# Self-attention taken chunk by chunk: one chunk behind the second cross attention, three inside the tree layer

### Which function is being tuned?

```python
x = x + cross_attention_0(norm(x), ctx)
x = x + selective_scan(norm(x))
x = x + moe_with_residual(norm(x))
x = x + cross_attention_1(norm(x), ctx, mask)     # 16 heads, softmax over 128 keys
x = x + self_attention(norm(x))                   # below
x = x + fff_attention(norm(x))                    # below

def self_attention(h):                            # one head of 128, 64 rows of one sequence
    q, k, v = split(h @ W)
    s = triu(q @ k.T / sqrt(1))                   # then zeros become -9e15
    return softmax(where(s == 0, -9e15, s)) @ v

def fff_attention(h):
    q, k, v = tree_q(h), tree_k(h), tree_v(h)
    return softmax(q @ k.T * 128 ** -0.5) @ v

def tree(h):                                      # 15 nodes, 16 leaves of width 64
    leaf = walk(h @ node_w + node_b)              # four decisions per row
    sel = one_hot(leaf, 16)
    hidden = relu(h @ w1[l] + b1[l]) * sel[l]     # for all 16 leaves
    return sum(hidden[l] @ w2[l]) + sel @ b2
```

### Which lines change?

The barriers around the self-attention go, and so do the runs of idle products there. Rows of three chunks are normalised in the last turn of the second cross attention, and the projections of chunk 0 start there. Behind it come the self-attention of chunk 0, the projections and values of all chunks, and nodes and paths of chunk 0. The dense stage starts on chunk 0 then. The softmax, the outputs, the second normalisation and the tree's decisions of chunks 1 to 3 are single steps on a list `later`; four points of each group (after half of `hidden`, after `hidden`, in the middle of `leaves_out`, behind it) count the steps, for TensorE, VectorE and ScalarE alike. The one-hot rows go to memory by the chunk, ahead of the first group of that chunk. VectorE normalises all tiles of a chunk itself; before, GpSimd did one of four. New buffers of one chunk (`sc0`, `eqz0`, `pd0`, `pdT0`) lie at the end of the pool, and GpSimd fills the mask ahead of the second cross attention's loop. The arithmetic of every row stays.

```diff
-        wqkv = at(0, (384,))
+        sc0, eqz0 = at(23552, (CT, S)), at(23808, (CT, S))
+        pd0, pdT0 = at(24064, (CT, P)), at(24576, (CT, P))
+        wqkv = at(25088, (384,))
+        keep = at(25472, (S,))
...
+        norms = [(k, c) for k in (4, 5) for c in range(CH)]
+
+        def rows_done(k, c):
+
+            return 4 * CH + 3 + norms.index((k, c))
+
+        later = [{}, {0: "exp", 1: "weights", 4: "outputs", 5: "norm5", 6: "rows5", 7: "nodes", 8: "paths"}]
+        for s0 in (10, 20):
+            later.append({s0 + n: step for n, step in enumerate(
+                ("scores", "exp", "weights", "outputs", "norm5", "rows5", "nodes", "paths"))})
...
+            sp.wait_ge(S_("x1_km"), 2 * T)
+            for g2 in range(3 * CH):
+                c = g2 // 3
+                if g2 % 3 == 0:
+                    if c:
+                        rows_out(c)
+
+                    sp.wait_ge(leaf_out[c % 2], 16 * (c // 2 + 1))
+                if g2 >= 2:
+                    sp.wait_ge(S_("lf_m"), 2 * (g2 - 1))
                 spread(g2)
...
-            end_phase(g, 1)
-            layernorm(4)
-
-            g.memset(pd, 0.0).then_inc(S_("pd_zero"), 1)
+
+            g.wait_ge(S_("me_y"), CH)
+            g.memset(pd0, 0.0).then_inc(S_("pd_zero"), 1)
             g.memset(keep, 1.0).then_inc(S_("g3"), 1)
...
                     queries(t + 2)
                     project_values(t + 1)
+                    if t == T:
+                        rows_turned(4, 0, 0)
+                        rows_turned(4, 1, 1)
                     values(t - 1)
+                    if t == T:
+                        own_project(0, 0, 2)
+                        own_project(0, 1, 3)
                     turns1(t, 2)
...
             xattn1()
-            keep_busy(5, 4)
-            end_phase(pe, 2)
-
-            keep_busy(5, 8)
...
-            norm_transposes(4)
-            pe.wait_ge(S_("ln_ev"), 5 * CH + 2)
...
-            keep_busy(6, 6)
-            attend(0)
-            keep_busy(5, 8)
-            end_phase(pe, 2)
-
-            keep_busy(5, 10)
-            norm_transposes(5)
-            pe.wait_ge(S_("ln_ev"), 6 * CH + 2)
-            pe.wait_ge(ld["tree"], 16 * 23)
...
+            own_products(0, 4)
+            own_project(1, 0, 2)
+            own_project(1, 1, 3)
+            rows_turned(4, 2, 5)
+            own_values(0, 6)
+            pe.wait_ge(S_("x1_add"), T)
+            own_values(1, 7)
+            own_weights(0, 0)
+            own_outputs(0, 4)
+            pe.wait_ge(S_("sa_qk"), 4)
+            own_project(2, 0, 2)
+            own_project(2, 1, 3)
+            own_products(1, 1)
+            rows_turned(4, 3, 5)
+            own_values(2, 6)
+            rows_turned(5, 0, 0)
+            pe.wait_ge(S_("sa_qk"), 6)
+            own_project(3, 0, 2)
+            own_project(3, 1, 3)
+            pe.wait_ge(S_("sa_vev"), 3)
+            own_values(3, 6)
+            nodes(0, 7)
+
+            def later_chunks(s):
+
+                for c in range(1, CH):
+                    step = later[c].get(s)
+                    if step == "scores":
+                        own_products(c, 7)
+                    elif step == "weights":
+                        if c == 1:
+                            pe.wait_ge(S_("sa_vev"), CH)
+                        else:
+                            pe.wait_ge(S_("tr_sel"), c)
+                        own_weights(c, 6)
+                    elif step == "outputs":
+                        if c == 1:
+                            pe.wait_ge(S_("tr_sel"), 1)
+                        own_outputs(c, 7)
+                    elif step == "rows5":
+                        rows_turned(5, c, 6)
+                    elif step == "nodes":
+                        nodes(c, 7)
+                    elif step == "paths":
+                        paths(c, 6)
...
-            def leaves_out(g2):
+            def leaves_out(g2, s):
 
                 c, w = divmod(g2, 3)
                 r = slice(32 * w, 32 * w + 32)
                 pe.wait_ge(S_("lf_m"), 2 * (g2 + 1))
-                if g2 == 0:
-                    pe.wait_ge(S_("tr_sel"), CH)
+                if g2 % 3 == 0:
+                    pe.wait_ge(S_("tr_sel"), c + 1)
...
+                        if k == NB // 2:
+                            later_chunks(s)
                         mm = pe.matmul(o, w2[:, w, k, :], hT[g2 % 2][:, k, :], start=False, stop=(k == NB - 1))
...
-            for c in range(CH):
-                hidden(0, (2 * c, 2 * c + 1))
-                paths(c)
-            for g2 in range(3 * CH + 1):
-                if 0 < g2 < 3 * CH:
-                    hidden(g2)
-                if g2 == 1:
-                    pe.wait_ge(S_("tr_sel"), CH)
-                    keep_busy(6, 24)
+            pe.wait_ge(S_("at_own"), 2)
+            hidden(0, range(2))
+            paths(0, 7)
+            pe.wait_ge(S_("sa_qk"), 2 * CH)
+            hidden(0, range(2, 4))
+            later_chunks(0)
+            hidden(0, range(4, NB))
+            later_chunks(1)
+            for g2 in range(1, 3 * CH + 1):
+                if g2 < 3 * CH:
+                    hidden(g2, range(4))
+                    later_chunks(4 * g2)
+                    hidden(g2, range(4, NB))
+                    later_chunks(4 * g2 + 1)
                 if g2 == 3 * CH:
 
                     pe.wait_ge(S_("lf_oev"), 3 * CH - 1)
                     pe.wait_ge(S_("lf_h"), NB * 3 * CH)
                     own_scores(0)
                     own_scores(1)
-                if g2:
-                    leaves_out(g2 - 1)
+                leaves_out(g2 - 1, 4 * g2 + 2)
+                later_chunks(4 * g2 + 3)
...
+                    if t == T:
+                        late_newton(0, early)
+                        late_rows(4, 0)
+                        late_rows(4, 1)
...
+            late_moments(1, chunk_tiles(3))
+            own_masked(0, 4)
+            own_lowered()
+            own_maximum(0)
+            own_less(0)
+            late_rows(4, 2)
+            late_newton(1, chunk_tiles(3))
+            own_probabilities(0)
+            late_rows(4, 3)
+            own_add(0, 4)
+            late_moments(2, chunk_tiles(0))
+            own_masked(1, 1)
+            late_newton(2, chunk_tiles(0))
+            late_rows(5, 0)
+            own_lowered()
+            own_maximum(1)
+            own_less(1)
+            decide(0, 7)
...
+            def later_chunks(s):
+
+                for c in range(1, CH):
+                    step = later[c].get(s)
+                    if step == "scores":
+                        own_masked(c, 7)
+                        own_lowered()
+                        own_maximum(c)
+                        own_less(c)
+                    elif step == "exp":
+                        own_probabilities(c)
+                    elif step == "outputs":
+                        own_add(c, 7)
+                        late_moments(2 + c, chunk_tiles(c))
+                    elif step == "norm5":
+                        late_newton(2 + c, chunk_tiles(c))
+                        late_rows(5, c)
+                    elif step == "nodes":
+                        decide(c, 7)
+                    elif step == "paths":
+                        select(c, 6)
+
             for g2 in range(3 * CH + 1):
+                later_chunks(4 * g2)
                 if g2 < 3 * CH:
 
                     dve.wait_ge(selx_in[g2 % 2], 32 * (g2 // 2 + 1))
                     for half in range(2):
+                        if half == 1:
+                            later_chunks(4 * g2 + 1)
                         kk = slice(NB // 2 * half, NB // 2 * (half + 1))
                         dve.wait_ge(S_("lf_h"), NB * g2 + kk.stop)
                         dve.tensor_tensor(hT[g2 % 2][:, kk, :], hT[g2 % 2][:, kk, :], selx[g2 % 2][:, kk, :],
                                           ALU.mult).then_inc(S_("lf_m"), 1)
```

More of the change, by code:

```diff
@@ L562, in _ @@
                                 pattern=[[1, S]], channel_multiplier=-1).then_inc(S_("keep"), 1)
-            end_phase(g, 1)
-            layernorm(5)
+            g.wait_ge(S_("keep"), 2)
+            for t in range(T):
+                normalise1(t, 0)
+                normalise1(t, 1)
+                if t + 2 < T:
+                    masked_keys(t + 2)
             g.wait_ge(S_("lf_o"), 3 * CH - 1)
@@ L754, in xattn0, with rows_turned, own_project @@
                     late(t)
+            def rows_turned(k, c, b):
+                n = norms.index((k, c))
+                for m in range(CT):
+                    pe.wait_ge(S_("ln_xn"), tiles_before(4, 0) + CT * n + m + 1)
+                    tr = pe.transpose(ps(b)[:, P * m:P * m + P], xn[:, n % 2, m, :], ident[:])
+                tr.then_inc(S_("ln_tr"), 1)
+            def own_project(c, w, b):
+                pe.wait_ge(ld["wqkv"], 16)
+                pe.wait_ge(S_("ln_ev"), rows_done(4, c))
```

(186 more changed lines are left out.)

34 lines of the change are left out of this document (8 added, 26 removed).

### Where does the old version spend its time?

How to read it: one execution, slowest core, us unless ns; L and a number is a source line. 1 busy time by engine, 2 the same in 40 slices (tenths; PEclk the granted TensorE clock), 3 DMA queues, 4 the chain that set the end, 5 groups by cost and what they waited for, 6 DMA issues and landing times.

```text
span 814.5 us, 17395 instructions
## 1 busy us (share of the span) xinstructions
PE 742.9 (91%) x6646; PEld 462.2 (57%) x6651; DVE 527.8 (65%) x1009; ACT 423.1 (52%) x1454; POOL 315.1 (39%) x240
## 2 busy tenths in 40 slices
PE   8889999999887788988996899997889899999997
PEld 6678787878663233334373566664554354454646
DVE  5766957877748999997566877776462532423425
ACT  2545547464654867781203799994425223424321
POOL 1356513222223979894721588885010000000000
PEclk9999999999998989999896899999889999999999
DMA  7302530330000000000000000000005535434201
GB/s 194 89 19 56 128 101 8 99 104 14 2 2 26 1 0 1 1 0 27 0 1 1 1 3 3 3 2 12 1 1 94 127 68 68 77 65 91 52 0 52
DMA packets 24460, 32.49 MB, mean 40 GB/s; under 512 B 3514, under 2 KB 18650, under 8 KB 24218
## 3 DMA queue, kind: packets, MB, share of 16 engines
q1 hardware_dynamic: 24378, 31.39, 16.9%
HBM read 29.94 MB, written 1.44 MB: 39 GB/s over the span
## 4 chain that ended last, share of the span: by engine, by line
PE 35%; DVE 10%; POOL 7%; ACT 5%; issue 4%; DMA 1%; PEldq 0%; DVEq 0%; SPq 0%; ACTq 0%; POOLq 0%; PEld 0%
PE bank L1071 9%; PE bank L1088 7%; POOL pool L483 5%; PE bank L1096 4%; DVE pool L1451 3%; POOL pool L475 2%; PE bank L976 2%; ACT pool L1777 2%; ACT bank L1811 2%; DMA pool<-leaf_rows 1%; PE bank L958 1%; PE bank L1032 1%; DVE xn L1178 1%; PE bank L587 1%; PE bank L797 1%
## 5 line engine op out<-in xcount | busy, mean ns | idle before, releaser
L1918 ACT ACTIVATE pool<-bank,b 128x512 f32<-128x512 f32 x96 | 66.0, 688 | 112.4 <-PE bank L1071 112.4
L465 POOL TENSOR_TENSOR pool<-pool,rs 128x1024 f32<-128x1024 f32 x32 | 60.7, 1897 | 139.0 <-DVE rs L1271 139.0
L1777 ACT ACTIVATE pool<-bank,nmx 128x128 f32<-128x128 f32 x256 | 90.1, 415 | 10.3 <-DVE nmx L1366 9.3
L1720 ACT ACTIVATE pool<-bank,nmx 128x128 f32<-128x128 f32 x256 | 90.0, 422 | 0.1
L516 POOL TENSOR_TENSOR pool<-pool 128x512 f32<-128x512 f32 x64 | 81.5, 1305 | 16.9 <-ACT pool L1821 16.8
L1071 PE MATMUL bank<-xnT,w 128*128 128x512 f32 x192 | 84.9, 592 | 0.0
L483 POOL TENSOR_TENSOR pool<-pool,rs 128x1024 f32<-128x1024 f32 x32 | 60.6, 1896 | 54.3 <-DVE rs L1392 53.9
L1451 DVE TENSOR_TENSOR_SCAN pool<-bank,pool 128x512 f32<-128x512 f32 x64 | 76.3, 1210 | 2.3 <-issue 1.6
L567 POOL MEMSET pool<- 128x2048 f32 x1 | 1.8, 1805 | 186.8 <-PE bank L1088 186.8
L1720 ACT ACTIVATION_READ_ACCUMULATOR pool<-bank,nmx 128x1 f32 x256 | 67.2, 262 | 0.0
L921 PE MATMUL bank<-pool,ident 128*128 128x512 f32 x128 | 67.0, 609 | 0.0
(11 more groups left out here) (206 smaller groups left out, 1456.9 us busy)
## 6 DMA issues: line engine op xcount, KB each, us to landing
pool<-in_ctxT SPq DMA_DIRECT2D x32, 192.0 KB, 4.2
pool<-leaf_rows SPq DMA_DIRECT2D x12, 512.0 KB, 9.8
bselb<-leaf_rows SPq DMA_DIRECT2D x12, 512.0 KB, 10.5
cx<-in_ctx SPq DMA_DIRECT2D x8, 192.0 KB, 2.8
ctxT<-in_ctxT SPq DMA_DIRECT2D x1, 1536.0 KB, 9.5
x_sb<-in_x SPq DMA_DIRECT2D x4, 256.0 KB, 10.1
w<-in_q_w SPq DMA_DIRECT2D x2, 512.0 KB, 4.0
w<-in_k_w SPq DMA_DIRECT2D x2, 512.0 KB, 4.3
```

The source lines that it names most:

```text
L465: g.tensor_tensor(own, own, rs[:, t % 2, 8 * half:8 * half + 8, None].broadcast_to([P, 8, KEYS]), ALU.mult).then_inc(S_("xa_norm"), 1)
L1720: ex = act.activation(prob[t % 2][:, h, :], ps(g)[:, P * j:P * j + P], ACT.Exp, bias=nmx[:, h:h + 1], accum_out=sm[:, t % 2, h:h + 1])
L1777: ex = act.activation(prob1[t % 2][:, h, :], ps(g)[:, P * m:P * m + P], ACT.Exp, bias=nmx1[:, h:h + 1], accum_out=sm1[:, t % 2, h:h + 1])
L1918: act.activation(hT[g2 % 2][:, k, :], ps(n % 4), ACT.Relu, bias=b1[:, w, k:k + 1]).then_inc(S_("lf_h"), 1)
```

### What were the times without the change?

| what | before |
|---|---|
| time, median of 3 runs | 815.45 us (811.52 to 815.62) |
| time of the profiled execution, and its span | 816.22 us, 814.5 us |
| busy in the span | TensorE 742.9 us, VectorE 527.8, ScalarE 423.1, GpSimd 315.1 |
| share of the chain that ended last | TensorE 35%, VectorE 10%, GpSimd 7%, ScalarE 5% |
| TensorE clock granted, 560 to 580 us | 0.74 |
| TensorE clock granted, 600 to 610 us and 630 to 640 us | 0.72 and 0.83 |
| TensorE busy, 560 to 580 us | 16.35 us, 7.47 us of VectorE, 6.31 of ScalarE |
| TensorE busy, 650 to 760 us | 110 us of 110, clock 1.00 |
| VectorE busy, 720 to 760 us | 15.14 us |

### What happened to the run time?

New time over old: 0.9842, so faster.

The changed kernel takes 800.4 us (median of 4 runs, 799.52 to 801.51), the kernel before 814.18 us (median of 4, 811.52 to 815.62). The ratio is 0.9842, 95% interval 0.9811 to 0.9872: 1.6% faster. The profiled execution has a span of 797.7 us, where that of before had 814.5, so the two traces differ by 16.8 us and the medians by 13.8. The traced execution of before was 2 us above its median.

The account below looks back on a forecast made before the run. The prediction took the kernel as bound by TensorE from 634.49 us on, after a serial stretch of 74 us. Its terms, 30 - 9.5 - 3.5 - 3 = 14 us gained, gave 801 us, range 791 to 810.

Parts of the forecast that it names:

- The start of the bound stage: Serial stretch ahead of the dense stage becomes one chunk's: leaves_out of group 0 starts near 603 to 604 us, 30 us earlier.
- Work moved into the bound stage: Three chunks of TensorE work, about 3.6 us each, enter the dense stage: 11 us, 1.5 in the transfer wait, leaving 9.5.
- A stall of 3.5 us in the middle of the first leaves_out: Chunk 1's second normalisation comes late for the transposes in the middle of leaves_out: 3 to 4 us of stall.
- 3 us of clock beside it: Without idle products TensorE's clock falls in the wait for the transfer, costing some 3 us more.
- The other side: In-order queues block at later steps: six stalls of 4 us plus 8 us clock loss give 820 us; chance of slower 0.06.

### Why was the prediction right?

**The main cause.** The time fell because only one chunk of four has to pass the serial road of self-attention, normalisation and tree decisions before the TensorE-bound dense stage can start; the waits of the other three are filled with dense products. In the traces leaves_out of the first group starts at 607.43 us instead of 634.49, 27.1 us earlier, and 10.3 of these are given back inside the stage. With the same steps of chunks 1 to 3 run one chunk after the other ahead of the dense stage the kernel took 840.5 us, some 40 us more than the changed kernel's 800.4; this is the price of their waits when nothing fills them, and not the gain over the kernel before, which ran all four chunks side by side. With barriers and idle products taken out of the kernel before, and the chunks left together, it took 813.32 us against 812.35: that part of the change is worth nothing that the runs can tell.

**The start of the bound stage: 30 us earlier forecast, 27.1 measured.** The mechanism was right and the size 3 us too large. Chunk 0 was forecast to be selected 25 us behind 559.92 us, where the last product of the cross attention came before, at 585 us; it was at 589.12. Its first scores came at 568.41, and from there to the selection it took 20.7 us. The new work stands in TensorE's in-order queue ahead of the cross attention's last products, so the last of them came at 567.58 us. That order is not what cost the 4 us: with the new work put behind the cross attention the first scores came at 569.78 us, later still. Which part of the 25 us was too small stays open; one piece of the queue shows, as the normalised rows of chunk 0 lay ready for nodes at 584.29 us and nodes started at 586.29, behind the projections and values of chunk 3. The road from the selection to leaves_out was forecast as unchanged, 18 us, and measured 18.3.

**Work moved into the bound stage: 9.5 us forecast, 8.4 measured.** The forecast took 3.6 us of TensorE work for each of three chunks and let 1.5 of it fall into the wait for the transfer. Measured are 3.46 us for each of chunks 2 and 3 and 1.52 for chunk 1, whose scores, transposed probabilities and outputs (1.9 us) ran ahead of the stage. Another 0.4 us, which the forecast did not have, are dense products that ran slower right behind the scores.

**A stall of 3.5 us in the middle of the first leaves_out, and 3 us of clock beside it: the first did not occur.** This is the step of the prediction that failed: it added two costs that overlap. TensorE waited 5.0 us for the first products of VectorE, then ran the first half of leaves_out at the low clock (6.31 us instead of 3.63), and by the time it asked for the rows of chunk 1 they lay ready, with no idle time. With 22 idle products in the wait the half ran at full rate (3.70 us instead of 6.38 in the timelines) and a stall of 1.37 us appeared in its place; the kernel took 799.51 us. And the clock's cost was set against zero, with the kernel before taken to run at full clock from the start of leaves_out on, though its granted clock was 0.83 from 630 to 640 us and it lost 1.8 us at the same place: 3.2 in all, 1.4 more than before. Forecast together 6.5 us, measured 1.4.

The Trainium skill, page "TensorE: Matmul & The Clock Gate", section "HAM oscillation — how this bites in real kernels", describes this: a wait for a DMA leaves the engine throttled when the next tile starts. The trace agrees in the fact: behind the wait the eight products took 6.31 us, against 3.63 for the same eight one group later.

**The sum.** 27.1 - 8.4 - 0.4 - 1.4 is 16.9, and the traces differ by 16.8 us; the forecast was 14. The medians differ by 13.8. That the forecast of 801 meets 800.4 within a microsecond is owed in part to chance: the start was taken 3 us too favourably, the losses 6 us too dearly, and the traced executions lie 3 us further apart than the medians. Most of these 3 us lie ahead of the stretch that was changed. From the cross attention's last product but one to the end the kernel before took 257.3 us, the same kernel without barriers and idle products 257.4, the changed kernel 240.0 (241.1 with the 22 idle products added); but that product came at 557.22 us in the first and at 553.54 in the second. Executions that run the same code up to there thus differ by some 4 us, and whether the changed kernel loses anything there stays open.

**The other side.** That the in-order queues would block each other at the later steps and add six stalls of 4 us did not come about: between 620 and 760 us TensorE was busy 140 us of 140, at clock 1.00, with VectorE at 65 us. TensorE's steps of chunk 2 start 3.9 to 9.7 us apart, with dense work between them, and the trace of the kernel with all chunks ahead of the stage shows the single waits that they have to cover: 0.7 to 4.3 us.

**Not settled.** Whether the overlap with the last turn of the cross attention and the idle products in the transfer wait are each worth the 1 to 2 us that the traces show could not be resolved by the runs, whose intervals are some 5 us wide. That VectorE now normalises all tiles of a chunk, where GpSimd did one of four, was not run by itself.

### What carries over to other kernels?

When a serial chain of small steps stands ahead of a stage that one engine bounds, send one chunk down the chain and hang the other chunks' steps into the bound stage, spaced so that each step's wait is shorter than the work between: here the steps of chunk 2 were spread over 29 us of dense products (630.75 to 660.35 us) and hid a chain that takes 20 us per chunk when it is run by itself, for 3.5 us of TensorE work. Price such a move as (start of the bound stage, earlier) minus (work moved into it, at full clock), and ask, before adding a slow clock and a stall at the same spot, whether the one covers the other: here filling the wait won back 1.1 of 3.2 us. Measure idle products and barriers ahead of a chain that waits on other engines before you count them as cost or gain; here dropping 60 products and two barriers moved nothing.

### What did the runs show of the hardware?

- In a chain of short steps TensorE's clock stayed low all through: in the kernel with all chunks ahead of the dense stage TensorE was busy 3.55 to 4.63 us of every 10, and the granted clock stayed at 0.50, the 1.2 GHz level, for 30 us. The chain of a chunk repeated at 19.90 us twice to the hundredth; at the full-rate times of its six TensorE steps it would take 16.1.
- Taking two barriers and 60 idle products out of the kernel before left the stretch from the last cross attention product to leaves_out at 74.57 us. The equality is a sum of differences: 1.3 us lost where the first outputs behind a wait ran slower (3.29 instead of 2.05 us), 1.3 us won later.
- The same code does not meet the low clock at the same places in every execution: the projections of chunk 3 took 1.89 us in the trace of the changed kernel (granted clock 1.00 from 580 to 590 us) and 3.52 in that of the kernel with idle products added further on (0.83).
